# Finer waits on the GELU tiles and an early copy of the second FFN product out of PSUM

### What is the reference?

```python
def reference(x, Wqkv, bqkv, Wout, bout, ln1_g, ln1_b, w1, b1, ln2_g, ln2_b, w2, b2):
    ...
    x = x + _L0_attn_ref(_layernorm(x), Wqkv, bqkv, Wout, bout)
    x = x + _L0_ffn_ref(_layernorm(x), ln1_g, ln1_b, w1, b1, ln2_g, ln2_b, w2, b2)
    return x

def _L0_ffn_ref(x, ...):                      # x: [8, 4096, 1024]
    h = layer_norm(x, ln1_g, ln1_b)
    h = jnp.einsum('bsd,hd->bsh', h, ternary_quant(w1)) + b1    # hidden 4096
    h = jax.nn.gelu(h, approximate=False)
    h = layer_norm(h, ln2_g, ln2_b)           # over the 4096 hidden features
    return jnp.einsum('bsh,dh->bsd', h, ternary_quant(w2)) + b2
```

### What does the change do?

Three things change. In the first product each step `m` from the third on waits for the GELU of step `m-2`, the one that read the same PSUM buffer, where before every second step waited for both earlier GELUs. In `y2_tile` the wait on the GELUs is per step and not per four. And `dv_tail` copies `py2` into `outbuf` right after its two reductions and signals `bpy2`; the next `y2_tile` waits for that signal in place of `bfin`, and the later scaling works in place on `outbuf`.

```diff
@@ y2_tile (TensorE)
                 if j >= 1:
-                    te.wait_ge(bfin.h, j)
+                    te.wait_ge(bpy2.h, j)
                     te.wait_ge(bsumrd.h, j)
...
-                    if m % 4 == 0:
-                        te.wait_ge(bh4.h, min(32 * p + m + 4, 32 * (p + 1)))
+                    te.wait_ge(bh4.h, 32 * p + m + 1)
@@ first product (TensorE)
                 for m in range(32):
-                    if m % 2 == 0 and 32 * p + m >= 2:
-                        te.wait_ge(bh4.h, 32 * p + m)
+                    if 32 * p + m >= 2:
+                        te.wait_ge(bh4.h, 32 * p + m - 1)
@@ dv_tail (VectorE)
                 bsumrd.inc(dv.reduce_sum(out=stB[:, P + 9:P + 10],
                                          in_=psumSQ[:, 32:64], axis=AX.X))
+                dv.wait_ge(by2.h, j + 1)
+                if j >= 1:
+                    dv.wait_ge(bow.h, 16 * j)
+                bpy2.inc(dv.tensor_copy(out=outbuf[:, :], in_=py2[:, :]))
                 dv.drain()
...
-                dv.wait_ge(by2.h, j + 1)
-                if j >= 1:
-                    dv.wait_ge(bow.h, 16 * j)
-                dv.scalar_tensor_tensor(out=outbuf[:, :], in0=py2[:, :],
+                dv.scalar_tensor_tensor(out=outbuf[:, :], in0=outbuf[:, :],
                                         scalar=stB[:, P + 12:P + 13],
                                         in1=beta2b[:, :], op0=ALU.mult,
                                         op1=ALU.add)
```

More of the change, by code:

```diff
@@ L144, in build_program @@
     bvar2 = S("bvar2"); bsd2 = S("bsd2")
-    bfin = S("bfin"); bow = S("bow")
+    bfin = S("bfin"); bow = S("bow"); bpy2 = S("bpy2")
     esA = ExitStack()
@@ L1091, in build_program @@
         "bsumrd": NT, "by2": NT, "bvar2": NT, "bsd2": NT,
-        "bfin": NT, "bow": 16 * NT,
+        "bfin": NT, "bow": 16 * NT, "bpy2": NT,
         "bzt": 2 * NT, "bze": 2 * NT,
```

### What does the profiler show before the change?

One profiled execution on the slowest core, in us unless ns is written; L12 is line 12 of the kernel. 1 busy time (PEld: TensorE's weight loads), 2 busy tenths in 40 slices (PEclk: granted clock), 3 DMA queues, 4 the chain that ended last, 5 costly groups with the idle time before them and its releaser, 6 DMA issues.

```text
span 2805.5 us, 34407 instructions; the slowest of 8 cores (2768.0 to 2805.5 us)
## 1 busy us (share of the span) xinstructions
PE 1658.9 (59%) x10928; PEld 916.5 (33%) x10928; DVE 1010.7 (36%) x2702; ACT 771.5 (27%) x1313; POOL 118.0 (4%) x217
## 2 busy tenths in 40 slices
PE   0345654535363356667675766666676767657666
PEld 0122221212121114344343443443443443434433
DVE  0566543444452241422513324325225134133233
ACT  0123356556551002122122122221221221221211
POOL 2111011111100000000000000000000000000000
PEclk9977777767786578788888998998998989989988
DMA  9865445554525900100000001001001000000000
GB/s 136 211 191 190 137 145 165 159 167 153 174 82 111 152 14 24 36 20 20 30 21 27 20 23 35 20 20 38 20 20 31 20 27 21 30 27 20 20 16 16
DMA packets 203590, 195.32 MB, mean 70 GB/s; under 512 B 160404, under 2 KB 160405, under 8 KB 203415
## 3 DMA queue, kind: packets, MB, share of 16 engines
q0 software_dynamic: 31200, 92.34, 12.1%
q1 hardware_dynamic: 157952, 67.18, 10.1%
q10 hardware_dynamic: 14264, 33.62, 3.2%
HBM read 117.55 MB, written 50.33 MB: 60 GB/s over the span
## 4 chain that ended last, share of the span: by engine, by line
PE 47%; ACT 12%; DVE 12%; issue 10%; DMA 7%; DVEq 7%; SPq 4%; ACTq 1%; POOL 1%; POOLq 0%
PE py L719 18%; PE py L678 17%; PE pqkv L578 6%; DMA wstg<-w 6%; ACT h4buf L486 4%; PE patt L657 2%; DVEq L950 2%; DVEq L793 2%; SPq L315 2%; DVE outbuf L1034 1%; SPq L309 1%; DVEq L1041 1%; DVE kvtmp L834 1%; DVE xring L955 1%; ACT qhat L379 1%
## 5 line engine op out<-in xcount | busy, mean ns | idle before, releaser
L719 PE MATMUL py<-z1T,w1p 128*128 128x256 bf16 x4096 | 519.4, 283 | 332.5 <-ACT h4buf L486 331.1
L578 PE MATMUL pqkv<-wqkvp,h1T 128*128 128x512 bf16 x1536 | 398.5, 426 | 376.6 <-DVE qkvb L823 343.8
L678 PE MATMUL py<-w2p,h4buf 128*128 128x512 bf16 x2048 | 541.9, 398 | 125.4 <-DVE outbuf L1042 124.1
L719 PEld LDWEIGHTS py<-z1T,w1p 128*128 128x128 bf16 x4096 | 396.7, 101 | 455.8 <-issue 396.6
L578 PEld LDWEIGHTS pqkv<-wqkvp,h1T 128*128 128x128 bf16 x1536 | 162.4, 107 | 612.0 <-issue 474.3
L486 ACT ACTIVATE h4buf<-py,beta1c 128x256 bf16<-128x256 f32 x512 | 241.2, 474 | 433.2 <-PE py L719 432.6
L992 DVE TENSOR_TENSOR h4sq<-h4buf 128x128 bf16<-128x128 bf16 x1024 | 223.1, 225 | 299.2 <-PE psumSQ L687 254.8
L1050 DVE CAST z1T<-pzT 128x128 bf16<-128x128 f32 x256 | 56.6, 283 | 753.1 <-PE pzT L699 752.5
L687 PE MATMUL psumSQ<-onesb,h4sq 128*128 128x1 bf16 x1024 | 167.4, 163 | 84.4 <-DVE h4sq L992 84.4
L687 PEld LDWEIGHTS psumSQ<-onesb,h4sq 128*128 128x128 bf16 x1024 | 102.6, 100 | 225.3 <-issue 116.3
L684 PE MATMUL psumSQ<-onesb,h4buf 128*128 128x1 bf16 x1024 | 173.2, 169 | 0.0
(11 more groups left out here) (125 smaller groups left out, 1260.7 us busy)
## 6 DMA issues: line engine op xcount, KB each, us to landing
wstg<-w POOLq DMA_DIRECT2D x128, 512.0 KB, 6.3
xbufA<-x SPq DMA_DIRECT2D x32, 512.0 KB, 5.3
xbufB<-x SPq DMA_DIRECT2D x32, 512.0 KB, 4.0
out<-outbuf ACTq DMA_DIRECT2D x32, 512.0 KB, 2.8
h1scr<-h1buf ACTq DMA_DIRECT2D x32, 256.0 KB, 5.5
qhscr<-qhat ACTq DMA_DIRECT2D x32, 256.0 KB, 2.6
wqkvp<-wqkv POOLq DMA_DIRECT2D x8, 768.0 KB, 26.3
h1T<-h1scr SPq DMA_TRANSPOSE x256, 3.1
```

The source lines that it names most:

```text
L578: mm = te.matmul(out=pq[i % 4][:, :], lhsT=h1T[:, (g % 2) * 4096 + c * 512 + s * 128: (g % 2) * 4096 + c * 512 + (s + 1) * 128], rhs=wqkvp ...
L678: mm = te.matmul(out=py2[:, hh * 512:(hh + 1) * 512], lhsT=h4m, rhs=w2p[:, m * D + hh * 512:m * D + (hh + 1) * 512], start=(m == 0), stop= ...
L719: mm = te.matmul(out=py1[m % 2][:, :], lhsT=w1p[:, c * H + m * 128:c * H + (m + 1) * 128], rhs=z1T[:, c * 256:(c + 1) * 256], start=(c == ...
```

### How fast was the old version?

| what | value |
|---|---|
| time, median of 2 runs | 2910.51 us (2857.09 to 2963.93) |
| the profiled execution's own time | 2807.11 us |
| its span, slowest core (core 1) | 2805.5 us (cores 2768.0 to 2805.5) |
| PE busy | 1658.9 us, 59% |
| PE weight loads busy | 916.5 us, 33% |
| DVE busy | 1010.7 us, 36% |
| ACT busy | 771.5 us, 27% |
| granted TensorE clock, core 1 | 0.838 of full speed |
| granted clock from 2100 to 2350 us | 0.90 |

### Faster or slower?

Faster: a run takes 6.1% less time than it did.

| | before | after |
|---|---|---|
| median of all runs, us | 2835.7 (10 runs) | 2632.47 (11 runs) |
| lowest, us | 2794.58 | 2626.88 |
| profiled execution, span of the slowest core, us | 2805.5 | 2627.2 |
| start of the first GELU table load (end of stage A), us | 1068.82 | 1065.88 |
| granted TensorE clock of that core | 0.838 | 0.828 |

The ratio of after to before is 0.9387, 95% interval [0.9365, 0.9409]: 6.1% faster, about 172 us on a kernel that takes 2800 us. In some executions of any of these kernels one die is granted a lower clock and takes longer; ratios and comparisons here leave those out, and so the median of all runs of before lies above 2800 us.

What follows compares the result with a forecast made beforehand. TensorE's waits for ScalarE in the first product were taken to lie on the path that sets the end. -209 + 41 = -168 us led from 2910 to 2742 us, set at 2725 us given the scattered runs, range 2620 to 2805 us.

Steps and rivals of the forecast that it cites:

- The 209 us of the first product: First product: waiting only for the needed GELU saves 0.87 us per two steps, 240 times, 209 us in all.
- a loss of 41 us: VectorE's tail: the early copy adds about 1.28 us to its chain, 32 times, 41 us in all.
- a gain of up to 124 us: Next second product: its 124 us wait for the finished output looks removed by the copy; almost nothing was expected.
- the wait would only move to the squares: Second product: after its first step TensorE needs VectorE's squares, so the wait moves to their row, already holding 84 us.
- case of a slower kernel: First product: denser matmuls granted the low clock, 240 x 0.96 + 41 = 271 us more, about 3180 us; slower: chance 0.02.
- the finer wait inside the second product would change nothing: Second product: the per-step wait finds all GELUs done, so it changes nothing.
- The level was too high: Whole kernel: 2910 us before gave 2742 us; with the 2807 us profile and scattered timed runs, 2725 us was taken.

### Why was the prediction right?

The time was forecast at 2725 us (2620 to 2805) as the sum of 209 us won and 41 us lost, 168 us net. The change measured 2632.47 us, a ratio of 0.9387 [0.9365, 0.9409], or about 172 us off 2800 us. The mechanism of the gain was right. That the sum came out to within 4 us was in part luck, and the level was not.

**Main cause.** In the first product TensorE alternates between two PSUM tiles. The old wait asked for both earlier GELUs before every second step, so TensorE stood still 0.72 us in every 2.62 us, the time of two steps. With a wait on the GELU that read the same tile, 240 matmuls (30 steps) run unbroken for 27.96 us and two steps take 1.75 us, which is the figure forecast. The kernel before with these waits alone has a ratio of 0.9361 [0.9314, 0.9408], not told apart from the whole change: they took off about 179 us, the whole change 172 us. The rest of the change adds up to nothing that can be told from zero.

**The 209 us of the first product: right at an equal clock, too high in what it brought.** ScalarE loads its GELU table at the start of a pair's first product and its table for the root in the tail of the pair's first tile, so the stretch from the one to the other holds the first product and the second product of the first tile. Where the second product ran at the full clock throughout, this stretch took 65.48 us before and 52.92 us with the new waits alone, 12.56 us less, which would be 201 us in 16 pairs. Added up as they ran, the 16 stretches of those two profiles fell from 1052.7 to 870.5 us, by 182 us, and the timed gain was 179 us.

**The early copy was forecast to be a loss of 41 us and not a gain of up to 124 us: right in kind.** The copy takes 1.22 us, 32 times, 39 us. Both halves of a pair grew by about 1.1 us: the stretch just named from 52.9 to 54.1 us at the full clock, and the stretch from the root's load to the next pair's GELU load from 43.7 to 44.8 us. The Trainium skill, VectorE: DVE Perf Modes, section Why PSUM operands drop a tier, says that 32-bit operands in PSUM get no faster mode; the trace agrees, with 1220 ns for the copy of 1024 columns out of PSUM against 1225 ns for the addition of two 32-bit tensors of the same width in SBUF.

**That the wait would only move to the squares: shown.** TensorE's idle time before the second product's matmuls fell from 125.4 to 33.8 us, and that before the matmul on the squares rose from 84.4 to 198.1 us. When the second tile of each pair left out its squares, the same copy made the kernel 113 us faster (from 2528 to 2415 us). When the copy was made and not used, with the release as late as before, the kernel took the time of the changed one (ratio 0.9398 [0.9331, 0.9466] against 0.9387). In this kernel the release is worth something only where nothing else that VectorE makes in that order is needed right behind it.

**What the sum lacked: the granted clock.** The prediction used the low clock only for its case of a slower kernel and held all else at one level. Two effects of it stand beside the sum. With the new waits alone, three or four of the first steps of the second product run at the lower level in 13 of 16 pairs (0.91 us a step against 0.48 us, granted clock 0.86 against 1.00 over 12 us); such a pair took about 2.1 us more than one without them, 1.6 us of it in those steps. With the copy's delay added, used or not, most pairs have no such steps, and this pays most of the copy back: the changed kernel can't be told from the waits alone. With the old waits the same copy cost 68 us and not 39 us in the timed runs, and 50 us in the profile, where six pairs had their stretch of 66.6 us lengthened to between 67.8 and 71.9 us. So the net figure owes its closeness to two misses that cancel: the waits alone brought about 179 us and not 209, and the copy beside them about 7 us, which can't be told from nothing, and not 41. The Trainium skill, TensorE: Matmul & The Clock Gate, Part 1, says that the hardware's look at TensorE's activity runs freely and isn't tied to the kernel, so that the point of change depends on where the work lands. By that rule a delay of 1.2 us may change which steps are slow, and the traces agree: behind waits on the same two tiles, the same matmuls ran at either level. But the place was no matter of chance from pair to pair: it came back in 13 and 12 of the 16 pairs of two profiles of the kernel with the new waits alone. What decides it beforehand no run here shows.

**The case of a slower kernel did not come.** The prediction's only way to a slower kernel was that the denser matmuls of the first product were granted the lower clock throughout. The 240 matmuls took 27.96 us, 0.117 us each, where sixteen at the lower level took 3.58 us before, 0.22 us each; so only a small part of them, at the start, can have run at it.

**That the finer wait inside the second product would change nothing: off by a little.** Alone this wait measured 0.6% slower, ratio 1.0060 [1.0036, 1.0083]. Its profile shows 0.1 us a pair, 2 us in all, and the rest is open.

**The level was too high.** The forecast of 2725 us stands on a base of 2725 + 168 = 2893 us, chosen from two timed runs (2857 and 2964 us) and one profile (2807 us). Further runs put the kernel before at 2800 us. The term that failed is this base, by 93 us, and it is nearly the whole distance from 2725 us to the 2632 us measured, which lie only 12 us inside the range.

### What carries over to other kernels?

With two PSUM buffers, let the producer wait for the consumer of the buffer it is about to fill, not for the last consumer. The check is one line of arithmetic on the trace: the time that the producer spends on both buffers (here two steps, 2 x 0.875 us) against the time from the start of a step until its buffer is free again (here 1.60 us to the end of its GELU and 0.15 us for the way back). Where the second is no longer than the first, the finer wait leaves no gap. When a resource is released early, look for the next thing that the waiting engine needs and ask in which order its maker comes to it: if that order hasn't changed, the idle time moves one row down and the cost of the release stays. When a wait is halved or a delay added, judge single parts by stretches at a known granted clock, since the clock can hide or nearly double a term of one or two per cent.

### What did the runs show of the hardware?

- A delay of 1.2 us of VectorE's work in each tail went with a change of the clock that TensorE was granted in a later product. Without it three or four steps were granted 1.2 GHz in 13 of 16 pairs (12 of 16 in a second profile), with it, as an unused copy, in 3 of 16. The stretch from the GELU table load to the root's took 55.0 us without the delay and about 54.1 us with it, though that holds 1.15 us more work. What exactly fixes the grant isn't shown.
- A scaling of 128x1024 with 32-bit operands took 1.28 us from PSUM and 1.28 us from SBUF; moving its input bought nothing.
- With the squares of the second tile left out and the early release in place, TensorE stood still for only 1.98 us in the middle of a pair and kept the full clock across it (1.00 from 1700 to 1741 us); in the changed kernel it idled 12.17 us there and restarted at the lower level (0.91 us a step). Over the whole run its 128x512 matmuls fell to 377 ns in the mean, from 392 ns in the changed kernel and 407 ns with the waits alone.
